# Moving the loads and fills around the start of a cross-attention: first queries, context, key slots and their rows of ones

### Which function is being tuned?

```python
def _proj(x, w):
    n, l, _ = x.shape
    return (x @ w.T).reshape(n, l, H, D).transpose(0, 2, 1, 3)
q = _proj(query, wq)          # query: layer-normed x, (2, 256, 256)
k = _proj(key, wk)            # key = value = ctx_1024, (2, 4096, 256)
v = _proj(value, wv)
scores = jnp.einsum('nhqd,nhkd->nhqk', q, k) / SCALE
scores = jnp.where(mask, scores, -jnp.inf)
attn = jax.nn.softmax(scores, axis=-1)
out = jnp.einsum('nhqk,nhkd->nhqd', attn, v)
...
x = x + _L0_xattn_ref(_layernorm(x, axis=-1), ctx_1024, ctx_1024, ...)
x = x + _L0_attn_ref(_layernorm(x, axis=-1), ...)
x = x + _L0_ffn_ref(_layernorm(x, axis=-1), ...)
```

### Which lines change?

The first four pairs' queries are loaded in six transfers after chunk 4 instead of one pair at a time after chunks 7, 9, 10 and 14. The context of chunk 10 is issued before the first keys instead of after them. The ones of key slots 1 and 2 are set one side at a time between low parts; those of slot 3 follow the last low part, and those of slot 4 follow the split of the first maxima. Slot 3's keys are loaded after the keys of chunk 14 are stored, no longer after all projections. ScalarE waits for the store of the last keys before the exponential of step 4 instead of before all of them; TensorE waits for the cleared ps_v at the first product with values. Two constants of VectorE's are set at its start.

```diff
+            def load_context(c):
+
+                sp.wait_ge(ctx_split, c - 1)
+                sp.dma_start(ctx_raw[:, c % 2], ctx_in[c]).then_inc(ctx_in_s[c % 2], 16)
+
+            def store_k(c):
 
                 b, j = c // NC, k_buffer(c)
-                if c < CHUNKS - 2:
-                    sp.wait_ge(ctx_split, c + 1)
-                    sp.dma_start(ctx_raw[:, c % 2], ctx_in[c + 2]).then_inc(ctx_in_s[c % 2], 16)
...
+            def load_first_queries():
+
+                for side in range(2):
+                    base = GROUP_ROWS * side
+                    for row, part in QUERY_ROWS:
+                        heads = q_parts[part, side:2 * QSLOTS:2].rearrange("s d q -> d s q")
+                        sp.dma_start(qst[base + row:base + row + D, :, :].bitcast(F32), heads).then_inc(first_q_in, 16)
...
             for c in range(CHUNKS):
-                serve_chunk(c)
+                if c + 2 < CHUNKS and c != NC:
+                    load_context(c + 2)
+                store_k(c)
                 if c == 3:
                     serve_q()
-                if c == NC - 1:
+                if c == 4:
                     sp.wait_ge(max_rows_clear, 1)
                     sp.wait_ge(q_out, 16 * PARTS * KIN)
+                    load_first_queries()
+                if c == NC - 1:
+                    load_context(NC + 2)
                     batch_stored()
                     load_keys(0)
-                    load_queries(0)
...
-                if c in (NC + 1, NC + 2, CHUNKS - 2):
-                    load_queries(1 if c == NC + 1 else 2 if c == NC + 2 else 3)
+                if c == CHUNKS - 2:
+                    sp.wait_ge(ctx_split, CHUNKS)
+                    load_keys(3)
             sp.wait_ge(v_ps, 2 * CHUNKS)
-            for e in range(2):
-                sp.wait_ge(k_out[0][e], 16 * k_uses(CHUNKS - 1) + 16)
-            for half in range(3, HALVES):
-                load_keys(half)
+            load_keys(4)
...
-            for c in range(6, 9):
+            def set_ones(slot, side):
+
+                rows = slice(GROUP_ROWS * side + MAX_ROW, GROUP_ROWS * side + MAX_ROW + 2)
+                pool.memset(kst(slot)[rows, :].bitcast(F32), 1.0).then_inc(ones_set, 1)
+                pool.wait_ge(ones_set, 2 * slot + side + 1)
+
+            pool.wait_ge(q_out, 16 * PARTS * KIN)
+            for c in range(6, 8):
                 low_chunk(c)
-            pool.wait_ge(ctx_split, 9)
-            pool.wait_ge(q_out, 16 * PARTS * KIN)
-            set_ones(1)
-            for c in range(9, 11):
+                pool.wait_ge(ctx_split, c + 1)
+                set_ones(1, c - 6)
+            for c in range(8, 11):
                 low_chunk(c)
...
-            for c in range(11, 14):
+            for c in range(11, 13):
                 low_chunk(c)
-            pool.wait_ge(ctx_split, 14)
+            pool.wait_ge(ctx_split, 13)
             for e in range(2):
                 pool.wait_ge(k_out[1][e], 16 * k_uses(LAST_ODD) + 16)
-            set_ones(2)
-            for c in range(14, CHUNKS):
+            for c in range(13, 15):
+                set_ones(2, c - 13)
                 low_chunk(c)
-            pool.wait_ge(v_ps, 2 * CHUNKS)
-            for slot in range(3, HALVES):
-                set_ones(slot)
+                pool.wait_ge(ctx_split, c + 1)
+            low_chunk(15)
+            pool.wait_ge(ctx_split, CHUNKS)
+            for side in range(2):
+                set_ones(3, side)
...
             split_max(0)
+            pool.wait_ge(neg_ready, 1)
+            pool.wait_ge(v_ps, 2 * CHUNKS)
+            for side in range(2):
+                set_ones(4, side)
...
+                if c == 0 and g == KP_SLOT:
+                    for e in range(2):
+                        act.wait_ge(k_out[0][e], 16 * k_uses(CHUNKS - 1) + 16)
...
-            for e in range(2):
-                act.wait_ge(k_out[0][e], 16 * k_uses(CHUNKS - 1) + 16)
             for kind, n, c in JOBS[:-1]:
...
                     if a % PAIR_STEPS == 0:
-                        pe.wait_ge(q_in[slot], LOADS * (pair // QSLOTS + 1))
+                        if pair < QSLOTS:
+                            pe.wait_ge(first_q_in, LOADS)
+                        else:
+                            pe.wait_ge(q_in[slot], LOADS * (pair // QSLOTS))
...
-                if g % PAIR_STEPS == 0 and g > 0:
+                if g == 0:
+                    pe.wait_ge(pv_clear, 1)
+                elif g % PAIR_STEPS == 0:
                     pe.wait_ge(oT_ready, g // PAIR_STEPS)
...
-            for v in range(2):
-                pe.wait_ge(v_stored[v], CHUNKS)
+            pe.wait_ge(v_stored[0], CHUNKS)
             pe.wait_ge(masks_ready, 3 * NC)
             pe.wait_ge(consts, 3)
             pe.wait_ge(v_ones, 2)
-            pe.wait_ge(pv_clear, 1)
```

More of the change, by code:

```diff
@@ L67 @@
 PROBS = 7
+KP_SLOT = 4
 RING = 3
@@ L293, in perceiver_block @@
         stack_in = [sem(f"stack_in{j}") for j in range(HALVES)]
+        first_q_in = sem("first_q_in")
         q_in = [sem(f"q_in{j}") for j in range(QSLOTS)]
@@ L354, in _ @@
             sp.dma_start(w_g[:], gate_w.rearrange("(a p) n -> p a n", p=P)).then_inc(small_in, 16)
-            def serve_chunk(c):
+            def load_context(c):
+                sp.wait_ge(ctx_split, c - 1)
+                sp.dma_start(ctx_raw[:, c % 2], ctx_in[c]).then_inc(ctx_in_s[c % 2], 16)
+            def store_k(c):
                 b, j = c // NC, k_buffer(c)
-                if c < CHUNKS - 2:
-                    sp.wait_ge(ctx_split, c + 1)
-                    sp.dma_start(ctx_raw[:, c % 2], ctx_in[c + 2]).then_inc(ctx_in_s[c % 2], 16)
                 for e in range(2):
@@ L842, in _ @@
             dve.sem_inc(summed, 1)
+            for n in range(NE):
+                ins = dve.memset(rank[:, n:n + 1], float(NE - n))
+            mark(ins)
+            mark(dve.memset(ones_row[:], 1.0))
             def low_chunk(c):
@@ L917, in _ @@
                     dve.wait_ge(masks_ready, 3 * NC)
[L918 to L921, removed]
             dve.wait_ge(v_stored[1], CHUNKS)
```

### What did one profiled run look like?

One profiled execution on the slowest core, in us unless ns is written; L12 is line 12 of the kernel. 1 busy time (PEld: TensorE's weight loads), 2 busy tenths in 40 slices (PEclk: granted clock), 3 DMA queues, 4 the chain that ended last, 5 costly groups with the idle time before them and its releaser, 6 DMA issues.

```text
span 715.8 us, 14302 instructions
## 1 busy us (share of the span) xinstructions
PE 669.5 (94%) x5638; PEld 434.2 (61%) x5638; DVE 472.4 (66%) x801; ACT 431.4 (60%) x772; POOL 434.3 (61%) x250
## 2 busy tenths in 40 slices
PE   5997999599999999999979999999969789999997
PEld 4896776355555555555535555555545668888887
DVE  5444466458888888888868989897031475555543
ACT  4664433247888888788757788787742444444431
POOL 4454351557898888988867889787842423333310
PEclk9999899759999999999989999999998899999999
DMA  8798975723546454564993697431102122222000
GB/s 319 248 326 218 286 214 160 147 45 60 85 72 109 81 81 88 82 104 72 122 210 65 99 157 113 76 76 31 34 0 89 42 76 82 79 83 80 0 1 29
DMA packets 35358, 77.67 MB, mean 109 GB/s; under 512 B 7393, under 2 KB 18146, under 8 KB 31074
## 3 DMA queue, kind: packets, MB, share of 16 engines
q1 hardware_dynamic: 35298, 76.85, 47.1%
HBM read 55.32 MB, written 21.50 MB: 107 GB/s over the span
## 4 chain that ended last, share of the span: by engine, by line
PE 77%; issue 8%; DVE 3%; ACT 3%; POOL 3%; DMA 3%; SPq 2%; ACTq 0%; POOLq 0%; DVEq 0%
PE ps_v L1204 19%; PE ring L1189 16%; PE ps_a L1149 10%; PE ring L1176 6%; PE ring L1089 5%; PE ring L1090 4%; PE ring L1091 4%; PE ps_a L1089 2%; ACT up_high L746 2%; PE ps_a L1091 2%; PE ps_a L1090 2%; PE ps_v L1089 2%; DVE V L1052 1%; PE ps_v L1091 1%; PE ps_v L1090 1%
## 5 line engine op out<-in xcount | busy, mean ns | idle before, releaser
L887 DVE CUSTOM_DVE_ANT_0 xnT<-ps_a,mask_bias 128x1024 bf16<-128x1024 f32 x256 | 311.0, 1223 | 81.8 <-PE ps_a L1149 79.4
L565 POOL TENSOR_TENSOR probs_main<-probs_main,mask_int 128x1024 int32<-128x1024 int32 x110 | 259.5, 2379 | 58.4 <-ACT probs_main L699 57.7
L699 ACT ACTIVATE probs_main<-ring 128x512 f32<-128x512 f32 x440 | 237.7, 596 | 72.7 <-PE ring L1189 62.3
L1149 PE MATMUL ps_a<-kst_late,qst 50*128 50x512 f32 x400 | 153.6, 466 | 4.4 <-DVE unit_max L887 4.4
L1189 PE MATMUL ring<-qst,kst_late 50*128 50x256 f32 x800 | 151.1, 309 | 0.0
L1189 PEld LDWEIGHTS ring<-qst,kst_late 50*128 50x128 f32 x800 | 109.2, 189 | 63.1 <-ACT probs_main L699 29.0
L1204 PE MATMUL ps_v<-probs_main,V 128*17 128x256 f32 x1760 | 141.1, 394 | 1.1 <-POOL probs_main L565 1.1
L511 POOL TENSOR_TENSOR ctx_low<-ctx_raw,ctx_high 128x1024 fp32r<-128x1024 f32 x14 | 33.9, 2421 | 56.8 <-ACT ctx_high L634 51.0
L1149 PEld LDWEIGHTS ps_a<-kst_late,qst 50*128 50x128 f32 x400 | 62.8, 194 | 8.4 <-DVE unit_max L887 6.6
L609 POOL TENSOR_TENSOR down_low<-V,down_high 128x1024 fp32r<-128x1024 f32 x8 | 19.2, 2403 | 67.4 <-ACT down_high L754 67.4
L1089 PE MATMUL ps_a<-xnT_high,up_high 128*128 128x512 f32 x128 | 51.6, 403 | 8.4 <-DVE V L1052 8.4
(11 more groups left out here) (183 smaller groups left out, 1102.3 us busy)
## 6 DMA issues: line engine op xcount, KB each, us to landing
kst_late<-k_parts SPq DMA_DIRECT2D x150, 128.0 KB, 4.7
k_parts<-kp_main SPq DMA_DIRECT2D x20, 512.0 KB, 4.0
ctx_raw<-ctx_in SPq DMA_DIRECT2D x16, 512.0 KB, 5.4
V<-up_w SPq DMA_DIRECT2D x8, 1024.0 KB, 4.8
k_parts<-kp_odd SPq DMA_DIRECT2D x12, 512.0 KB, 3.5
kst_first<-k_parts SPq DMA_DIRECT2D x42, 128.0 KB, 4.4
V<-down_w SPq DMA_DIRECT2D x8, 512.0 KB, 3.9
o_rows<-w_q SPq DMA_DIRECT2D x12, 256.0 KB, 2.3
```

The source lines that it names most:

```text
L565: pool.tensor_tensor(tile.bitcast(I32), tile.bitcast(I32), keep, ALU.mult).then_inc(pool_masked, 1)
L699: act.activation(probs(g)[:, c * 512:(c + 1) * 512], ring[:, TURN["scores", g, c] % RING, :], ACT.Exp).then_inc(ring_done, 1)
L887: dve.tensor_tensor_reduce(unused[:, a % 2 * 1024:(a % 2 + 1) * 1024], ps_a[:, a % 2, :], mask_bias[:, t, keys * 1024:(keys + 1) * 1024], ...
L1149: ins = pe.matmul(ps_a[:, a % 2, c * 512:(c + 1) * 512], qst[base:base + ROWS, slot, t * P:(t + 1) * P], kst(half)[base:base + ROWS, at:at ...
```

### How fast was the old version?

| what | value |
|---|---|
| median of 3 runs | 712.25 us (711.97 to 728.23) |
| the profiled execution's own time | 717.86 us |
| its span | 715.8 us |
| TensorE matmuls (PE), busy | 669.5 us, 94% |
| VectorE (DVE), busy | 472.4 us, 66% |
| ScalarE (ACT), busy | 431.4 us, 60% |
| GpSimd (POOL), busy | 434.3 us, 61% |
| mean granted clock of TensorE | 0.961 |

### Did it help?

New time over old: 0.9862, so faster.

The changed kernel took 707.23 us (median of 17 runs, 702.32 to 720.81); the kernel before, run beside it, took 719.29 us (17 runs, 711.97 to 729.07). The medians are over all runs; the ratio leaves disturbed ones out and is 0.9862, with a 95% interval of 0.9829 to 0.9894: 1.4% faster, about 10 us. The profiled execution took 702.32 us, the fastest of the 17, and the one before the change 717.86 us: the two traces lie 15.5 us apart, so this one shows a favourable case.

What follows compares the result with a forecast made beforehand. The prediction took TensorE to bound the kernel, busy for nearly all of the attention. It summed 6.5 us (wait), 8.5 us (clock) and 2 us (first queries) to 17 us, so 695 us, range 687 to 705.

Steps and rivals of the forecast that it cites:

- The wait before the attention: Between projections and attention: TensorE's 7.46 us wait for the first maxima shrinks to about 1 us; gain about 6.5 us.
- The clock behind the wait: After that hole, at the attention's start: the clock stays up because the hole is gone; 8 to 9 us, counted 8.5.
- its other case: At the attention's start the clock falls all the same: only 8.5 us remain, 704 us, within 2% (chance of within 2%: 0.28).
- The first score tile: TensorE's 4.06 us wait for the first queries: with queries loaded at chunk 4, the keys end it about 2 us sooner.
- its way to slower: Sync queue at chunk 4 delays chunk 7's context, TensorE idles, clock falls for 20 us: about 716 us; slower: 0.04.
- The clock's recovery behind the tile: Behind the wait for the first queries: the clock of 0.84 may recover up to 3 us, none of it counted.

### Why was the prediction right in its direction and wrong in its size?

**The main cause.** The gain comes from GpSimd's order at the end of the projections. Before, it filled the ones of two key slots (7.36 us) ahead of the two short operations that give TensorE its first maxima, and TensorE waited 7.46 us; now the maxima are split at 117 us, 10 us before they are wanted. With that order alone put back, the kernel took 721.05 us where the changed kernel took 709.82 us on the same chip, and a wait of 7.52 us returned. With the query and context loads alone put back, the ratio to before was 0.9871, against 0.9862 and 0.9912 for the whole change: the loads carry nothing that can be measured.

**The wait before the attention: right.** The prediction counted 6.5 us for it. 7.46 us went away, and only 0.2 us for ScalarE's copy came in its place, since TensorE had other tiles to do meanwhile. In the trace after, no other wait of TensorE is seen between 127 and 300 us, so the later keys, the cleared accumulator and the later store held nothing up there. One of these moves has a share in the gain: before, TensorE also had to wait for its accumulator ps_v to be cleared, and VectorE did that here:

```profile
131.90 0.48 DVE L923 MEMSET ps_v<- 128x512 f32 x1
```

That ended at 132.38 us, 2.1 us after TensorE's last work ahead of the wait. By this row GpSimd's new order alone would have saved at most about 5.4 of the 7.46 us (an estimate; it was not run alone).

**The clock behind the wait: the step that failed.** The prediction added 8.5 us on the argument that the clock was low because of the wait, and would stay up without it. It fell all the same, 4 us after the projections' end, for 10.2 us in one execution and 13.7 us in another. With 20 extra matmuls in the first five steps it stayed at 1.00, so it is those steps, in which TensorE starts and stops, that lower it. From the first turn of maxima (TensorE's first work in the attention) to the sixth product with values the kernels without the wait and without extra matmuls took 19.2 to 22.4 us (mean of five executions 20.55), with 10.2 to 17.1 us of it at the low clock; those with the wait took 20.8 and 23.8 us (mean 22.3), with 16.7 and 23.8 us of it low. So the term is worth about 1.8 us by these few executions, 4.6 us in the best pair, not 8.5 us. Its size would have been about right had its condition held: in those five executions each us at the low clock cost 0.46 us, and by that line the stretch would take 14.5 us with no low clock at all, 9.3 us less than before (an estimate, drawn out beyond the executions). The prediction named the fall as its other case, with 704 us, and the clock did fall; that this case's 8.5 us lie near the 10 us measured is partly luck, for 2 us of them were for the first score tile, which brought nothing.

**The first score tile: wrong, worth 0.1 us and not 2.** The prediction took the queries, issued last, for what held up the first tile of scores, and expected the keys to end the wait 2 us sooner. The tile started at 70.75 us against 70.84 us. Six query transfers at chunk 4 took the sync queue for 4.81 us and delayed the context of chunk 7, which the prediction had named only as its way to slower; TensorE waited for it 1.1 us in one execution and 1.8 us in another. And the context of chunk 10 went out right behind the last store of keys ahead of the tile, so that the first load of keys went out 5.2 us after that store's issue began instead of 4.3 us. With chunk 7's context put ahead of the queries and chunk 10's behind the keys, the tile started at 69.90 us: 0.9 us was the most these runs found there. The clock's recovery behind the tile, which was rightly not counted, came in the fastest execution and in no other.

**The sum.** 7.3 us for the wait, about 1.8 us for the clock and nothing for the loads make about 9 us, against about 10 us measured (1.4% of 716 us) and 17 us forecast. The forecast also started from 712.25 us, the median of three runs, while 17 runs of the same kernel had 719.29 us: the measured ratio of 0.9862 on 712.25 us would be 702.4 us, inside the range of 687 to 705 us. So part of the miss in microseconds is the base, and the miss in the ratio, 0.976 against 0.986, is the clock and the tile.

**What stays open.** With GpSimd's order put back the ratio to the kernel before was 1.011 (interval 1.003 to 1.020). That rests on four runs, two of 716.5 and 718.2 us and two of 723.9 and 725.3 us, which all lie inside the spread of the kernel before on that chip (711.8 to 726.4 us); whether the early loads cost something there was not tried. GpSimd's order without the other moves was not run either, and whether it is TensorE's idle time or the kind of its matmuls that lowers the clock in the first steps was not taken apart.

### What carries over to other kernels?

When an engine that is only 60% busy does a long fill just ahead of a short result that the bottleneck waits for, put the short result first: the fill had no reader for microseconds. Do not count the end of a low clock together with the wait ahead of it; look at whether the engine runs densely afterwards, for here a start in stop and go lowered the clock by itself. And an early load on a queue that goes in program order can be paid for by the transfer that now stands behind it: look at what waits for that one.

### What did the runs show of the hardware that was not expected?

- The clock fell with no wait to speak of: TensorE was busy 3.68 of the 4.00 us before 131.4 us, then had 0.50 for 10.2 us.
- A low clock need not end when TensorE is busy again: at the attention's start it was busy for all of the 10.1 us from 131.4 us, at 0.50.
- The same kernel's low stretches have different lengths from one execution to the next: 10.2 and 13.7 us at the attention's start, 6.8 and 13.7 us at the wait for the strips (the output of the first heads, read back), none and 6.8 us around the first tile, at waits of 2.67 and 2.89 us. The two executions differ by 8 us in all. Over all eight profiled executions, waits of TensorE of 3.5 to 6.4 us for the strips came with 6.8 to 44.4 us of low clock; the execution with 44.4 us took 719.04 us, where the same kernel's shortest took 705.20 us.
- GpSimd took 1.8 us to fill 2 partitions of 2048 elements with ones (3.66 us for two), nearly as long as its 2.4 us for a subtraction over 128 partitions of 1024.
